# Recurrent and gated feed-forward layer: the gated product on GpSimd, the carry columns on ScalarE

### Which function is being tuned?

```python
xn = layernorm(x)                       # x: (8, 4096, 1024)
xi, z = split(xn @ W_in)                # 2 x 2048 columns
proj = xi @ W_xp                        # delta | B_raw (64) | C_raw (64)
a = exp(softplus(proj[..., :1]) * -exp(A_log))
B, C = B_raw @ W_B, C_raw @ W_C
h_t = a_t * h_(t-1) + B_t * xi_t        # along the 4096 tokens
y = (C * h + D * xi) * silu(z)          # silu(z) makes it the gated product
s = y @ W_out
g = silu(mixture of 4 low-rank experts over a 4096-wide relu FFN(xn))
out = x + s * g
```

### Which lines change?

The gated product leaves VectorE's program and is issued by GpSimd, chunk by chunk, behind the same waits. The copies of the carry columns leave GpSimd's program and are issued by ScalarE, each behind the silu of the following chunk. In the last slice GpSimd issues the WiT loads of a chunk behind that chunk's product.

```diff
 @@ gpsimd
+                def wit_load(i):
+                    e.wait_ge(xz_mm, 32 * (NS - 1) + 2 * i + 2)
...
-                for s in range(NS - 1):
-                    for mc in range(MC):
-                        e.wait_ge(h_done, MC * s + mc + 1)
-                        if s:
-                            e.wait_ge(hc_done, MC * (s - 1) + mc + 1)
-                        e.tensor_copy(hcar[:, mc:mc + 1], hb[(MC * s + mc) % 3][:, T - 1:T]).then_inc(hc_done, 1)
-                for i in range(16):
-                    e.wait_ge(xz_mm, 32 * (NS - 1) + 2 * i + 2)
...
+                for c in range(MC * NS):
+                    s, mc = divmod(c, MC)
+                    e.wait_ge(u_done, c + 1)
+                    e.wait_ge(xz_done, 2 * c + 2)
+                    if mc == 0 and s >= 2:
+                        e.wait_ge(out_mm, 4 * (s - 1))
+                    e.tensor_tensor(ych[s % 2][:, mc * T:(mc + 1) * T], ub[c % 2][:], sz[c % 3][:],
+                                    op=ALU.mult).then_inc(y_done, 1)
+                    if s + 1 == NS:
+                        wit_load(mc)
 @@ scalar
+                def carry(c):
+                    e.wait_ge(h_done, c + 1)
+                    if c >= MC:
+                        e.wait_ge(hc_done, c - MC + 1)
+                    e.activation(hcar[:, c % MC:c % MC + 1], hb[c % 3][:, T - 1:T], AF.Copy).then_inc(hc_done, 1)
...
                         e.activation(sz[c % 3][:], bank(XZ[(q + 1) % 3]), AF.Silu).then_inc(xz_done, 1)
                         if s + 1 < NS:
+                            if mc:
+                                carry(c - 1)
...
                     if s + 1 < NS:
+                        carry(MC * s + MC - 1)
                         decay(s + 1)
 @@ vector
-                        if mc:
-                            gated(c - 1)
...
-                    gated(MC * s + MC - 1)
```

More of the change, by code:

```diff
@@ L297, in _ @@
                 wout_v = wout_d.rearrange("(kc p) m -> p kc m", p=128)
+                def wit_load(i):
+                    e.wait_ge(xz_mm, 32 * (NS - 1) + 2 * i + 2)
+                    for j in range(2):
+                        k = 2 * i + j
+                        e.dma_start(out=WiT[:, k * 1024:(k + 1) * 1024].rearrange("p (kc m) -> p kc m", m=128),
+                                    in_=wit_v[:, :, k * 128:(k + 1) * 128]).then_inc(wa_in[i], 16)
                 e.dma_start(out=Wxp.rearrange("p (kc m) -> p kc m", m=129),
@@ L746, in b_times @@
                     e.tensor_tensor(bx[c % 2][:], bank(BB[mc % 2]), xi[c % 3][:], op=ALU.mult).then_inc(bx_done, 1)
[L748 to L755, removed]
                 e.wait_ge(cst_in, CST)
```

### What does the profiler show before the change?

The page is one execution under the profiler, slowest core; times in us unless marked ns, Lnnn a source line. Parts: engine busy times, 40 slices in busy tenths (PEclk is TensorE's granted clock), DMA queues, the critical chain, the costliest instruction groups (busy, mean ns, idle before and its releaser), DMA issues.

```text
span 1866.6 us, 24715 instructions; the slowest of 8 cores (1858.0 to 1866.6 us)
## 1 busy us (share of the span) xinstructions
PE 1728.5 (93%) x8723; PEld 761.2 (41%) x8896; DVE 942.5 (50%) x1126; ACT 419.6 (22%) x513; POOL 120.9 (6%) x197
## 2 busy tenths in 40 slices
PE   2719999999999999999999999999999999999998
PEld 1304444443434444434344444444444444444443
DVE  2419393939486776758261532624426245162452
ACT  1203233323233332322220211202112112121120
POOL 2231010000000000023100000000000000000000
PEclk9759999999999999999999999999999999999999
DMA  9995212212131312099943012021130210301102
GB/s 180 176 127 130 91 68 91 69 68 69 57 102 49 106 47 72 35 124 132 199 82 124 34 57 102 1 102 57 49 110 1 91 68 11 142 6 68 68 1 91
DMA packets 108680, 151.97 MB, mean 81 GB/s; under 512 B 73872, under 2 KB 74000, under 8 KB 106512
## 3 DMA queue, kind: packets, MB, share of 16 engines
q1 hardware_dynamic: 30240, 115.47, 17.3%
q0 software_dynamic: 78320, 34.92, 16.5%
HBM read 143.33 MB, written 41.94 MB: 99 GB/s over the span
## 4 chain that ended last, share of the span: by engine, by line
PE 80%; issue 10%; DVE 4%; DMA 2%; POOL 2%; ACT 1%; DVEq 0%; SPq 0%; ACTq 0%; POOLq 0%
PE ps L504 24%; PE ps L525 24%; PE ps L425 16%; PE ps L460 10%; PE ps L475 2%; PE ps L436 2%; POOL W_in L310 2%; DVE tb L806 1%; DMA braw<-b_stk 1%; DMA xld<-x 1%; PE ps L367 1%; DVE hb L797 1%; ACT sz L608 1%; DVE ub L813 0%; PE ps L375 0%
## 5 line engine op out<-in xcount | busy, mean ns | idle before, releaser
L425 PE MATMUL ps<-xnT,W_in 128*128 128x512 bf16 x1994 | 474.4, 382 | 3.9 <-issue 1.1
L504 PE MATMUL ps<-xnT,WiT 128*128 128x512 bf16 x1993 | 460.9, 380 | 7.4 <-POOL Bst L333 4.2
L504 PEld LDWEIGHTS ps<-xnT,WiT 128*128 128x128 bf16 x2048 | 191.5, 98 | 246.2 <-issue 32.0
L425 PEld LDWEIGHTS ps<-xnT,W_in 128*128 128x128 bf16 x2048 | 187.7, 98 | 230.2 <-issue 34.1
L525 PE MATMUL ps<-WoTb,hw 128*128 128x512 bf16 x1000 | 224.9, 379 | 1.4 <-issue 0.2
L460 PE MATMUL ps<-W_out,ych 128*128 128x512 bf16 x1003 | 222.2, 379 | 1.1
L847 DVE TENSOR_TENSOR st<-ps,st 128x1024 f32<-128x1024 f32 x32 | 39.2, 1225 | 342.5 <-ACT ps L633 342.5
L630 ACT ACTIVATE u<-ps 128x2048 bf16<-128x2048 f32 x64 | 120.1, 1877 | 386.4 <-PE ps L475 386.4
L834 DVE TENSOR_TENSOR hw<-u,w1r 128x2048 bf16<-128x2048 bf16 x64 | 78.4, 1226 | 207.3 <-ACT u L630 207.3
L838 DVE SCALAR_TENSOR_TENSOR vv<-ps,w2r 128x2048 bf16<-128x2048 f32 x64 | 146.7, 2292 | 40.7 <-PE ps L475 40.7
L525 PEld LDWEIGHTS ps<-WoTb,hw 128*128 128x128 bf16 x1024 | 99.6, 98 | 120.7 <-issue 1.8
(11 more groups left out here) (87 smaller groups left out, 954.4 us busy)
## 6 DMA issues: line engine op xcount, KB each, us to landing
xld<-x SPq DMA_DIRECT2D x60, 512.0 KB, 3.7
xnT<-xnT SPq DMA_DIRECT2D x16, 1024.0 KB, 5.8
s_scr<-ss SPq DMA_DIRECT2D x32, 512.0 KB, 2.6
st<-s_scr SPq DMA_DIRECT2D x32, 512.0 KB, 3.6
xt<-x SPq DMA_DIRECT2D x32, 512.0 KB, 4.5
out<-xt SPq DMA_DIRECT2D x32, 512.0 KB, 2.6
W_in<-w_in POOLq DMA_DIRECT2D x32, 256.0 KB, 13.9
WiT<-wi_t POOLq DMA_DIRECT2D x32, 256.0 KB, 7.8
```

Source lines behind the costliest of these rows:

```text
L425: i = e.matmul(bank(XZ[q % 3]), W_in[:, c:c + 128], x[:, kc * T:(kc + 1) * T], start=(kc == 0), stop=(kc == KC - 1))
L504: i = e.matmul(P[g % 2][:, j * 512:(j + 1) * 512], WiT[:, c:c + 128], x[:, kc * T:(kc + 1) * T], start=(kc == 0), stop=(kc == KC - 1))
```

### How long did it take before?

| | |
|---|---|
| times of three runs | 1868.46, 1874.02, 1985.41 us (median 1874.02) |
| the profiled execution's own time | 1868.12 us |
| span of its slowest core | 1866.6 us |
| TensorE matmuls busy | 1728.5 us (93%) |
| VectorE busy | 942.5 us (50%) |
| ScalarE busy | 419.6 us (22%) |
| GpSimd busy | 120.9 us (6%) |
| recurrent part | from about 70 to 904 us |
| idle of TensorE at the start of the feed-forward part, put down to GpSimd's table Bst | 4.2 us |
| granted clock of TensorE, mean of the eight cores | 0.980 to 0.985 |

### What was predicted before the run?

TensorE, busy 93% of the span, was taken to set the time. Against about 1871 us, -17 + 2 + 3 = -12 us gave 1860 us, 8 times in 10 between 1842 and 1896.

### Did it help?

The edit hardly moved the run time (+0.49%).

The change makes the kernel slower by half a per cent: 1877.64 us, median of 20 runs, against 1869.05 us. The ratio is 1.0049, with a 95% interval of 1.0033 to 1.0066, or 9.2 us. The forecast had been 1860 us. In some executions of either kernel the cores of one die ran at a lower clock and the time was some per cent longer; the ratios here leave these out.

The account below looks back on a forecast made before the run.

Parts of the forecast that it names:

- -17 us in the middle slices: Recurrent part: the chunk takes about 3.3 us, less than before, and most waits of TensorE for VectorE go, -17 us.
- +2 us in slice 0: Slice 0: work resumes later by one product and one silu after the weight loads, +2 us.
- +3 us before the feed-forward part: Before the feed-forward part: braw requested some 5 us later, after the last product; TensorE already waited for its table, +3 us.
- The step that failed: Each chunk: product starts as a scan ends, beside tb and bx (1.2 us), holding the next ub back 0.2 to 0.4 us.
- the estimate of what TensorE could win: Eight recurrent slices: at most 26 us, 1.4%, of TensorE's waits for VectorE, without slice 0's 39.7 us wait.
- the plain chunk of 3.64 us: VectorE's chunk of five operations: falls from 3.64 to about 3.04 us without the product, against 3.87 us of TensorE.
- its way to a loss of 40 us: Seven slices: product takes 2.1 us or more, chunk grows to 4.0 us, about 1912 us; slower by over 2%: 0.16.
- 1.4 us or more: GpSimd's product of 512 elements: some 1.4 us, perhaps more with two inputs, from 2.84 us for 1024 with one.
- the long wait: Slice 0: TensorE's one wait of 39.7 us, behind GpSimd's weight loads, is not removed by the change.

### Why was the prediction wrong?

The forecast was 1860 us, a gain of about 12 us, as the sum of -17 us in the middle slices, +2 us in slice 0 and +3 us before the feed-forward part. The kernel lost 9.2 us.

**The main cause of the loss is the last slice.** There GpSimd issues the loads of the feed-forward weights WiT and, behind them, of the small table braw, from which it makes Bst, which TensorE needs to begin. The products came between these loads, so that loads and braw were late and TensorE waited. With only the last slice's 16 products on GpSimd and all else as before the change, the kernel lost 0.52% (interval 0.35 to 0.69%), as much as with the whole change. With the full change but those 16 products back on VectorE, it stood at 1.0005 (0.9991 to 1.0018).

The prediction had seen this wait and said that braw would be requested some 5 us later, at a price of 3 us. This term was mis-sized: the stretch from the start of the last slice to the first feed-forward matmul grew by 7.7 us on the mean of the cores (105.5 to 113.2 us), and the first 32 matmuls by 2.3 us (7.26 to 9.54 us), since the granted clock was at its lower level after the idle time. That is 10 us where 3 were forecast. Counted from the start of the last slice, braw was requested 10.0 us later, not 5. With the loads issued ahead of the products it was requested 5.2 us later and half of the loss was left (1.0027, interval 1.0013 to 1.0042). So the forecast 5 us fit a queue in which the loads stand ahead of the products. With the loads behind the products, as in the change, GpSimd stood 2.8 to 7.2 us before one of its last loads on seven of the eight cores, which it did on no core before the change; the forecast had nothing for that. Why it stands there no run shows.

**The gain of the middle slices didn't come: -17 us was forecast, and the end of slice 6 came only 1.6 us earlier.** Slices 1 to 5 together were 2.5 us shorter. This is the larger part of the miss, some 14 us of the 21 between the forecast and the measured time; the last slice is 7. The step that failed is the one that has the product start as a scan ends, beside tb and bx, and delay the next ub a little. The next ub was not delayed at all (VectorE stood idle before it for 0.9 us in five slices, before and after). It is the scan that suffers. In a plain chunk the product starts 0.29 us after the scan and has to wait for it. But where VectorE norms tokens between ub and the scan, the product can get in first, and the scan is held: it took 2.17 us instead of 1.28, in three of the 16 chunks of each of the slices 1 to 6 (cores 2 and 6).

The arithmetic, from the start of the scan to the start of tb: 1.78 us before (with the product in it); 1.45 us after in a plain chunk (the product's 0.58 us gone, 0.25 added, since tb now follows the scan directly and waits for its end); 2.34 us after in a chunk whose scan is held. Three chunks thus win 0.33 twice and lose 0.56 once, 0.10 us, and measured 13.54 us before and 13.44 us after. With the product cut to one column in slices 0 to 6 (one execution) the scan was never stretched there, the three chunks took 12.54 us, and slices 0 to 6 together were 16 us shorter than before the change, the forecast's size, all of it in slices 1 to 5. So the estimate of what TensorE could win was right, and the mechanism by which it would be won was not.

Two sums of the prediction were too simple. It compared the plain chunk of 3.64 us with TensorE's 3.87; the three chunks above hold one norm and one pair of statistics and took 4.5 us each, with VectorE nearly without idle time. And its way to a loss of 40 us counted 4.0 - 3.64 us a chunk, though by its own premise TensorE's 3.87 us set the pace: that leaves 0.13 us a chunk, some 15 us.

By the page "SBUF — State Buffer" of the Trainium skill, section "Who interferes with whom", a VectorE instruction with two SBUF inputs contends with a GpSimd instruction that reads SBUF, the contention is an exclusive lock, and the order of issue decides who blocks. The trace agrees: the product ran from 444.00 to 445.53 us, and the scan that began at 444.44 us ended 1.08 us after that; in plain chunks the product that began 0.29 us after a scan took 1.94 us, to 0.95 us after the scan's end. Beside the statistics, which have one input, it took 1.15 us. Beside the norm and the held scan it took 1.53 us; what lengthened it there isn't shown.

**The product itself was cheaper than estimated.** 1.4 us or more was expected from a one-input operation of 2.84 us for 1024 elements; beside the statistics it took 1.15 us, and in the last slice with VectorE idle 1.17 us. By the page "GPSIMD Engine Reference" of the Trainium skill, section 3.1, a two-input operation costs about 2.6 cycles an element, an estimate of 1.11 us for 512 at the 1.2 GHz that the page gives; the trace agrees. The low price didn't help, since what mattered was which of the two engines got in first.

**Slice 0 was read rightly.** The forecast said that the long wait would stay, as the product stands behind the same loads as the carry copies had. From the end of GpSimd's loads to TensorE's next B product it took 2.85 us before (131.80 to 134.65) and 6.66 us after (127.87 to 134.53), 3.8 us more where 2 were forecast. But GpSimd's loads ended 2.9 us earlier on the mean of the cores, for a reason that no run shows, and slice 0 as a whole took only 0.9 us longer. What the forecast didn't weigh is that the carry copies alone would have freed slice 0: moved to ScalarE without the product, they made the kernel 0.34% faster (interval 0.19 to 0.49%), 6.4 us, with TensorE's 39.7 us behind GpSimd turned into 30.0 us behind the weights. In steps of the ratio: carry copies alone 0.9966, with the products of slices 0 to 6 on GpSimd 1.0005, with the last slice's too 1.0049.

What stays open: why GpSimd stands before its last loads; and why the kernel with bx ahead of tb lost another 7 us over the change. There the end of slice 6 came 7.1 us later than in the changed kernel (2.0 us of it in slice 0, 3.8 in slices 1 to 5), while the waits of TensorE explain only part: 9.5 us more on tb and 7.4 us less before the transposes.

### What carries over to other kernels?

Before giving work to an engine that also issues loads, read what stands behind that work in its queue and who waits for it: 16 products of 1.2 to 1.9 us between the loads cost 8 us at the far end (1.0049 against 1.0005), while the 112 others cost 7 us by taking back what the moved carry copies had won in slice 0 (1.0005 against 0.9966). Two engines that exclude each other must be followed through every kind of chunk, not the plain one alone: here one norm of 0.81 us ahead of the scan let the product in first, and one held scan undid what two plain chunks had won. And an operation moved away may have been filling the time in which its neighbour waits: 0.58 us removed was worth 0.33.

### What did the runs show of the hardware that wasn't expected?

- Two dependent VectorE operations in a row cost 0.25 us beyond the issue rate (scan to tb 1.45 us instead of 1.20); with bx between them the same wait appeared before ub, 0.17 us idle each time.
- GpSimd stood before one of its last WiT loads for up to 7.24 us, put down to "issue". In the kernel before, with a pair each 3.88 us and nothing between, it did so on none of the eight cores; with each product ahead of its pair of loads, as in the changed kernel, on seven; with the loads ahead of the products on one (2.08 and 4.54 us). On the slowest core the pairs had been 3.88 us apart from 861.26 to 876.78 us there too. Among the W_in loads of slice 0 it stood up to 5.74 us in the kernel before. The cause is open.
- How much dearer a wait at the start of the feed-forward part is than its length: where TensorE had stood 3.4 to 8.7 us, the next 32 matmuls took 8.7 to 9.8 us, with a granted clock of 0.75 on the mean from 912 to 925 us; where it had stood 2.5 us or less, before the change, with the last slice's products back on VectorE or with the loads ahead, they took 7.07 us.
